# Moving the PSUM evacuation of the first transposes from VectorE to ScalarE in a transformer layer

**Profile.** How to read it: one execution, slowest core, us unless ns; L and a number is a source line. 1 busy time by engine, 2 the same in 40 slices (tenths; PEclk the granted TensorE clock), 3 DMA queues, 4 the chain that set the end, 5 groups by cost and what they waited for, 6 DMA issues and landing times.

```text
span 2614.2 us, 27118 instructions; the slowest of 8 cores (2567.5 to 2614.2 us)
## 1 busy us (share of the span) xinstructions
PE 2191.7 (84%) x10624; PEld 998.6 (38%) x10624; DVE 804.0 (31%) x922; ACT 551.1 (21%) x529; POOL 8.9 (0%) x20
## 2 busy tenths in 40 slices
PE   0278989989898898989885877999999998999980
PEld 0234252443525243353521333444444443444430
DVE  2841331423132232323222782111111111233337
ACT  2003223131312313131034002333333331000000
POOL 0000000000000000000000000000000000000000
PEclk9998797989969798997976988999999998999995
DMA  5412020010202010030006333444444443544447
GB/s 164 161 49 97 1 97 1 33 65 1 97 1 97 1 61 37 1 113 1 1 26 232 119 123 127 143 148 161 153 145 153 161 149 118 152 135 136 135 124 243
DMA packets 56001, 258.93 MB, mean 99 GB/s; under 512 B 7491, under 2 KB 7620, under 8 KB 30148
## 3 DMA queue, kind: packets, MB, share of 16 engines
q1 hardware_dynamic: 53572, 240.42, 27.9%
q0 software_dynamic: 2304, 16.78, 1.8%
HBM read 240.40 MB, written 16.78 MB: 98 GB/s over the span
## 4 chain that ended last, share of the span: by engine, by line
PE 77%; DVE 15%; DMA 3%; issue 2%; ACT 2%; DVEq 1%; SPq 0%; ACTq 0%; POOLq 0%
PE ps L928 12%; PE ps L839 12%; PE ps L849 12%; PE ps L522 9%; PE ps L436 8%; PE ps L464 4%; PE ps L571 4%; PE ps L591 4%; PE ps L560 3%; DVE rrow L639 3%; PE ps L601 3%; PE ps L749 2%; DVE st L258 2%; PE ps L652 2%; DVE st L358 2%
## 5 line engine op out<-in xcount | busy, mean ns | idle before, releaser
L839 PE MATMUL ps<-h2T,wgb 128*128 128x512 bf16 x1408 | 314.0, 381 | 6.4 <-issue 6.4
L849 PE MATMUL ps<-h2T,wub 128*128 128x512 bf16 x1408 | 311.1, 379 | 0.0
L522 PE MATMUL ps<-wvb,h1T 128*128 128x256 bf16 x2048 | 238.3, 275 | 38.7 <-DVE vg L527 38.7
L609 ACT ACTIVATE p<-ps 128x1024 bf16<-128x1024 f32 (+7 forms) x256 | 166.5, 651 | 406.9 <-PE ps L601 406.2
L436 PE MATMUL ps<-h1T,wk_s 128*128 128x512 bf16 x1024 | 240.4, 397 | 12.7 <-ACT sgt L636 9.9
L522 PEld LDWEIGHTS ps<-wvb,h1T 128*128 128x128 bf16 x2048 | 197.9, 99 | 80.9 <-issue 56.8
L639 DVE RECIPROCAL rrow<-ps 1x1024 f32<-1x1024 f32 x16 | 104.7, 6546 | 392.8 <-PE ps L571 392.8
L859 DVE CAST uu<-ps 128x1024 bf16<-128x1024 f32 x44 | 53.9, 1225 | 526.7 <-PE ps L849 526.7
L839 PEld LDWEIGHTS ps<-h2T,wgb 128*128 128x128 bf16 x1408 | 138.3, 98 | 174.8 <-issue 10.5
L849 PEld LDWEIGHTS ps<-h2T,wub 128*128 128x128 bf16 x1408 | 137.8, 98 | 166.1 <-issue 0.3
L928 PE MATMUL ps<-dwb,hdnb 128*128 128x512 bf16 x896 | 194.0, 379 | 0.0
(11 more groups left out here) (77 smaller groups left out, 1491.3 us busy)
## 6 DMA issues: line engine op xcount, KB each, us to landing
wst<-wg_d SPq DMA_DIRECT2D x44, 1024.0 KB, 9.5
wst<-wu_d SPq DMA_DIRECT2D x44, 1024.0 KB, 7.1
dwst<-wd_d SPq DMA_DIRECT2D x176, 256.0 KB, 2.6
wst<-wq_d SPq DMA_DIRECT2D x16, 1024.0 KB, 6.8
wst<-wk_d SPq DMA_DIRECT2D x16, 1024.0 KB, 4.9
wst<-wv_d SPq DMA_DIRECT2D x16, 1024.0 KB, 6.8
xst<-x_l SPq DMA_DIRECT2D x16, 1024.0 KB, 4.8
wst<-wo_d SPq DMA_DIRECT2D x16, 1024.0 KB, 6.0
```

The lines of the kernel that those rows point to most:

```text
L522: lambda e: e.matmul(p[:, c:c + GH * 128], h1T[:, k, s * 128:(s + 1) * 128], wvb[pp][:, k, :], start=(k == 0), stop=(k == KC - 1)))(),
L609: e.activation(p_b[b][:, a:1024], PS[bb][:, a:1024], ACT.Exp, scale=CSC))(),
L839: lambda e: e.matmul(p[:, c:c + 512], wgb[b][:, k, :], h2T[:, k, c:c + 512], start=(k == 0), stop=(k == KC - 1)))(),
L849: lambda e: e.matmul(p[:, c:c + 512], wub[b][:, k, :], h2T[:, k, c:c + 512], start=(k == 0), stop=(k == KC - 1)))(),
```

**Timings so far.**

| | before |
|---|---|
| runs | 2610.55 and 2947.46 us (median 2779.01) |
| profiled execution, its own time | 2615.71 us |
| span of its slowest core | 2614.2 us |
| PE busy | 2191.7 us (84%) |
| DVE busy | 804.0 us (31%) |
| ACT busy | 551.1 us (21%) |
| 40 to 155 us: PE, DVE, ACT busy | 29.8, 92.4, 6.6 us |
| 40 to 155 us: granted clock, share of the DMA engines | 1.00, 0.43 |

**Computes.**

```python
def _layernorm(x, axis=-1, eps=1e-5):
    m = jnp.mean(x, axis=axis, keepdims=True)
    v = jnp.var(x, axis=axis, keepdims=True)
    return (x - m) / jnp.sqrt(v + eps)
...
    x = x + _layernorm(_L0_attn_ref(_layernorm(x, axis=-1), L0_attn_q_w, L0_attn_k_w, L0_attn_v_w, L0_attn_o_w, L0_attn_gate_w, L0_attn_gate_b), axis=-1)
    x = x + _layernorm(_L0_ffn_ref(_layernorm(x, axis=-1), L0_ffn_gate_w, L0_ffn_up_w, L0_ffn_down_w, L0_ffn_gate_s, L0_ffn_up_s, L0_ffn_down_s), axis=-1)
```

**Change tried.** The copy of each transposed tile from PSUM to `h1T` is done by ACT instead of DVE, and it is issued directly behind that tile's transposes instead of one tile later. On ACT it stands ahead of the next tile's square root. `flush_ev` is no longer called.

```diff
         tag = kb.do("V", lambda e: e.bn_aggr(mv2[:, :], st24[:, :]), inc=1)
-        if pend_ev is not None:
-            flush_ev()
         ts_ = kb.do("S", lambda e: e.activation(sqv[:, :], mv2[:, 1:2],
                                                 ACT.Sqrt, bias=epsv[:, 0:1]),
                     waits=[tag, tok_eps], inc=1)
...
         h1t_free[bx] = ttok
-        pend_ev = (pt, idx, ttok)
-    h1T_ready = flush_ev()
+        ev = kb.do("S", (lambda p=pt, i=idx: lambda e: e.copy(
+            h1T[:, :, i * 128:(i + 1) * 128], p[:, :].bitcast(BF16)))(),
+            waits=[ttok], inc=1)
+        tr_evac[idx % 2] = ev
+        h1T_done.append(ev)
+    h1T_ready = ev
```

**Outcome.** Run time stayed within half a per cent, down by 0.34%.

| | before | after |
|---|---|---|
| median of all runs, us | 2610.55 (31 runs) | 2602.35 (32 runs) |
| ratio after / before | | 0.9966, 95% interval 0.9954 to 0.9978 |
| profiled execution, its own time | 2615.71 | 2606.01 |
| span of its slowest core | 2614.2 (core 1) | 2604.5 (core 0) |
| DVE busy, ACT busy | 804.0, 551.1 | 784.3, 579.6 |

The kernel became faster by 0.34%: about 8.9 us of 2610.55 us, with 5.7 to 12.0 us as the interval. The median of 2779.01 us in the table of before was that of two runs, one of which fell into a slower state that the chip has whatever the kernel; the ratio leaves such runs out.

The account below looks back on a forecast made before the run. The prediction took a loop through ACT, 6.41 us a tile, to bound the first stage: 0.28 us saved in 15 tiles, 4.2 us, less 0.7 us for the last copy, leaves 3.5 us of 2610.55; forecast 2608 us, range 2590 to 2630.

Parts of the forecast that it names:

- That a loop and not DVE would set the new pace: First stage: ACT's in-order queue puts the next square root behind this tile's copy; that loop, 6.41 us, sets the pace.
- The sum of the loop, 6.41 us: First stage, one tile from normalise pass to next normalise pass: 6.41 us against 6.69 us before, saving 0.28 us a tile.
- normalise start to transpose start: First stage, loop term from the normalise pass on DVE to the transposes on PE: 1.49 us.
- transposes: First stage, loop term for one tile's transposes on PE: 1.86 us.
- hand-over from PE to the copy: First stage, loop term between the transposes and the copy out of PSUM: 0.46 us.
- copy start to square root start: First stage, loop term on ACT: copy of 1.88 us, then about 0.06 us to the square root.
- square root start to normalise start: First stage, loop term from the square root's start to the next normalise start: 0.66 us.
- DVE alone at about 5.4 us a tile: First stage: without the 1.22 us PSUM copy, DVE alone would need about 5.4 us a tile.
- The length of the copy: First stage, copy on ACT: 1.88 us at 2048 elements, extrapolated from the rows at 512 and 1024.
- The exposed last copy: End of first stage, ahead of the first projection: the last copy takes 1.88 instead of 1.22 us, 0.7 us more.
- No change behind the stage: Stages after the first: claimed to be untouched by the change.
- Table loads as the way to end slower: First stage, ACT: two 1.28 us loads in each of 16 tiles, 41 us, about 2648 us; slower by over 2%: 0.02.

**Why the prediction was right in direction and too small.**

The main cause: DVE set the pace of the first stage at 6.69 us a tile, and taking the 1.22 us PSUM copy off it handed the pace to a loop through ACT of 6.05 us, not to DVE, whose own chain needs 5.7 us. The loop runs from the normalise pass on DVE through the transposes on PE and the copy on ACT to the next tile's square root on ACT, which the next normalise pass needs. Fifteen tiles average 6.09 us on the slowest core, so 9.0 us were saved; 0.3 us were given back behind the last tile. The stage got 8.74 us shorter, and the kernel by 0.34% (ratio 0.9966, interval 0.9954 to 0.9978), about 8.9 us.

The forecast was a gain of 3.5 us and a time of 2608 us; the median measured is 2602.35 us. (2610.55 less 3.5 us is 2607, so the stated time lies 1 us above its own sum.) That the measured time falls into the forecast range of 2590 to 2630 us says little for the sum, since the kernel before falls into it too. The mechanism was right; the gain of the tile was mis-sized by more than half.

- **That a loop and not DVE would set the new pace: right, and shown.** With the copy left on ACT but issued behind the next square root the tile fell to 5.77 to 5.91 us, and with a third x buffer as well to 5.72 us. With 0.91 us of extra copying on ACT, in the changed kernel, it grew from 6.09 to 6.98 us. The Trainium skill says of this in the page "PSUM — Partial Sum Buffer", section "Engine vs sequencer instructions", that the queues of ScalarE, VectorE and GpSimd are strictly first in, first out. The trace agrees: a square root whose input was ready at 134.74 us started at 135.21 us, behind the copy ahead of it, 0.1 us before that copy ended.

- **The sum of the loop, 6.41 us: the step that failed.** It measured 6.05 us:

| term of one tile, us | forecast | measured |
|---|---|---|
| normalise start to transpose start | 1.49 | 1.61 |
| transposes | 1.86 | 1.87 |
| hand-over from PE to the copy | 0.46 | 0.08 |
| copy start to square root start | 1.94 | 1.77 |
| square root start to normalise start | 0.66 | 0.72 |
| sum | 6.41 | 6.05 |

  The hand-over is the mis-sized term. It was read off the last tile of the kernel before, the only one in which the copy visibly waited for the transposes. That tile is not like the others: with the same copy on DVE directly behind its transposes it started 0.10 us after them in the middle of the stage, and 0.46 us after them once more only in the last tile. The other errors are smaller and cancel to 0.02 us. The square root starts 0.10 us before the copy ahead of it has ended (1.77 us from start to start for a copy of 1.87 us), where 0.06 us between them had been added. Against this, two of the steps took 0.18 us longer together than in the kernel before: 0.11 us more from the normalise pass to the transposes, and 0.07 us more from the reciprocal to the normalise pass. Both fit a wait that the new engine adds (last section).

  The 6.05 us is one steady tile. Of the 15 tiles of this core 12 take 6.04 to 6.06 us, one 5.98 us, and two 6.34 and 6.36 us, and these two lift the average to 6.09 us. At that average 15 tiles are 4.8 us shorter than forecast, and the end another 0.4 us: together the distance from 3.5 to 8.74 us. The saving of a tile was a small difference of two large sums, 6.69 less 6.41 us, and a term that was off by a third of a microsecond more than doubled it.

- **DVE alone at about 5.4 us a tile: 0.3 us too low.** With the loop opened and a third x buffer it takes 5.72 us. In the kernel before, the copy on DVE covered the time of the square root; without it DVE waits 0.5 us for it in each tile. This did not touch the forecast, since the loop is longer.

- **The length of the copy: right.** Extrapolated from other ACT shapes to 1.88 us, it takes 1.87 us.

- **The exposed last copy: 0.7 us forecast, 0.3 us measured.** From the last normalise pass to the first projection it is 6.50 us instead of 6.22 us. The copy is 0.65 us longer, and the hand-over to it 0.36 us shorter; the transposes start 0.11 us later, and the first projection 0.12 us sooner behind the copy.

- **No change behind the stage: the traces bear it out.** DVE is busy for 711.10 us there against 711.20 us, PE for 2156.76 against 2161.88 us, and the stretch takes 2456.0 us against 2458.4 us on the two slowest cores, at a granted clock of 0.90 in both.

- **Table loads as the way to end slower: did not occur.** Copies and square roots alternate on ACT with no load between them.

- **Engine or order?** The change did two things: it moved the copy to ACT, and it issued the copy one step earlier. With the copy issued as early but left on DVE, the tile took 8.98 us instead of 6.69 us and the kernel 2649.06 us against 2609.27 us. On ACT, by the code, the earlier issue changes nothing: at the old place too the copy would stand ahead of the next tile's square root in ACT's queue, and every engine would get the same instructions with the same waits (no run was made of it). So the gain is that of the engine. What costs time on ACT is the place ahead of the square root, 0.2 to 0.4 us a tile: with the copy on ACT behind the next square root the ratio to the kernel before was 0.9948 (interval 0.9925 to 0.997). That this kernel is faster than the changed one as a whole is read from the stage in the traces; their intervals overlap.

**What to carry to other kernels.**

When work moves off the engine that bounds a stage, add up the loop that the new order closes as well as the busy time of the relieved engine: here 1.22 us taken off DVE became 0.6 us a tile. Put a long copy behind, not ahead of, the short operation on the same engine that the critical chain waits for. Take hand-overs from a tile in the steady state; where the first or last tile is the only one that shows them, give the sum a range that wide. Look also for waits that the old engine had already made: a step that now depends on one more engine can start later.

**What the runs showed of the hardware that was not expected.**

- The last copy of the stage on DVE starts 0.46 us after the transposes (2.47 us of idle time) where those in the middle start 0.10 to 0.12 us after them (2.12 us), in the same program. On ACT the last one takes 0.10 us. What delays the last one on DVE stays open; no run isolated it.
- It is not the only such delay. In the changed kernel the tenth copy on ACT starts 0.39 to 0.41 us after its transposes, on all eight cores, where the others take 0.08 to 0.10 us; and DVE is idle for 0.58 us instead of 0.17 us ahead of the third tile's normalise pass, again on all eight cores. The kernel before has the second delay too, ahead of the copy that follows the third tile's statistics (0.57 us instead of 0.16 us). On core 0 of the changed kernel:

```profile
63.02 1.35 DVE L368 TENSOR_SCALAR h1t<-xst,mv,rstd 128x2048 bf16<-128x2048 f32 x1 [0.58 <-issue]
...
109.24 1.87 ACT L382 COPY h1T<-ps 128x2048 bf16<-128x2048 bf16 x1 [4.30 <-PE ps L376]
```

  The profile shows no other wait that would fill the extra 0.3 to 0.4 us; the cause is not shown. A hand-over read from one tile can hold such a delay.
- On ACT an instruction starts some 0.1 us before the end of the one ahead of it: 0.91 us from start to start for a copy of 1.01 us, 1.77 us for one of 1.87 us. "ScalarE: Activation LUTs" of the Trainium skill, section "What ACT_TABLE_LOAD costs", gives about 93 ns for back-to-back ACTIVATE instructions; the trace shows the same size for copies.
- From the third tile on, the normalise pass of the changed kernel starts 0.33 us behind the start of the reciprocal, and the transposes 1.60 us behind that of the normalise pass; in the kernel before it was 0.26 us in all tiles, and 1.49 us in all but the first. This adds 0.18 us to the loop. It fits the code. The normalise pass needs the transposes of two tiles back to be done, and the transposes need the copy of two tiles back. With the copy on DVE both are known already, since that copy has waited for PE and runs on the same engine as the normalise pass; with the copy on ACT `kb.do` adds a wait for PE to the one and a wait for ACT to the other, from the third tile on. The second tile has no such waits, and takes 0.26 and 1.49 us in both kernels; with the copy issued early but on DVE it is 0.26 and 1.49 us in the later tiles too. No run took the waits alone away.
